# A gated delta net with a mixture of experts: a new order at the border of the last two stages, and the experts' sum on VectorE and GpSimd

## The chip, the core and the metric

The kernel runs on one core of one Trainium2 chip. The metric is the device time of the whole program in microseconds. PE is TensorE, DVE VectorE, ACT ScalarE, POOL GpSimd and SP the engine whose queue issues most transfers.

## The reference

The input has 8 x 1024 tokens of 128 features, float32. After a first layer (a gated delta net with 8 heads, which the change leaves alone) comes an MLP, and then a mixture of 8 experts of which the best two count for each token:

```python
x = x + h
m = rms_norm(x)
y = jnp.square(jax.nn.relu(m @ W_fc)) @ W_proj        # DFF = 512
...
probs = softmax(tokens @ gate_w.T); top2_w, top2_idx = top_k(probs, 2)
expert_out = silu(einsum('nh,edh->ned', flat, expert_w) + expert_b)   # 8 experts, 128 x 128
mixed = sum of the two chosen expert_out, weighted by top2_w
out = mixed @ combine_w.T ; x = x + out
```

`tokens` is the layer norm of the MLP's result.

## The kernel before

The 8192 tokens are 64 tiles of 128 (the partitions), 4 tiles are a group (GRP), and there are NG = 16 groups. The last two stages are written in one block, engine by engine. Each engine has a function `body(g, k)`, in which every statement is guarded by a lag: `within(g - 3)` means that in body g the engine does this step for group g - 3. `groups(eng, body, lag, n)` calls it for g from 0 to n + lag - 1, in the middle in a loop with two bodies. Within an engine the order of the statements is the order of execution; between engines semaphores (`wait`, `wait_ge`, `then_inc`) say when. Whatever stands behind a waiting instruction on its engine waits too.

**The MLP stage.** In body g SP loads group g (after `xs_sum` of group g - 2), and stores x1 and tT, the transposed normalised tokens, to memory. POOL squares (L1451), raises to a power (L1454, L1458), and forms the low half of tT, the split (L1462). DVE forms the low half of the MLP's input (L1527), scales (L1531), normalises the result, `t` (L1536), reduces the squares (L1542), adds the MLP's output for `x1` (L1557), takes its statistics (L1560 to L1568), sums two inputs (L1570) and copies the router's logits (L1573). PE does the projection of group g - 3 (L1676, 16 matmuls into bank 6), the first MLP matmuls of group g - 2 (L1684 to L1686, four banks), transposes of group g - 1 (L1691) and g - 4 (L1697), and logits of group g - 5 (L1703). ACT applies Relu (L1626) and Square (L1623) to the four banks of group g - 2, one after the other, and copies (L1634, L1639, L1640).

**Routing.** `shift(i)` (L1499, L1500), `expo(i)` on ACT and `route(i)` (L1506 to L1520, a chain of small operations in which each waits for the last) turn logits into the eight weights `wt` of every token, six of which are zero. Part 0 is the first 8 tiles, part 1 the other 56. Part 0 is done in bodies 16 to 18 of the MLP stage, part 1 behind it: `shift(1)` in front of the first mix, `route(1)` behind the mix of group 0.

**The expert stage.** For each tile t PE does eight matmuls of 512 columns (L1736 to L1739) into two banks, ACT applies Silu to both (L1658) into `act_o[j]`, POOL multiplies all eight experts with their weights (L1474, 128x1024, into `wtd[j]`), DVE sums over the experts (L1597) into `mix4`. PE transposes the mix of the group before (L1716, in front of tile j = 3), ACT copies it (L1649), PE multiplies with `combine_w` (L1723), DVE adds x1 (`residual`, L1588) and SP stores. There are four buffers `act_o` and four `wtd`, j = t mod 4: ACT may write tile t when POOL has read tile t - 4 (`e_wtd`), and POOL when DVE has read it (`e_mix`). The two stages have a border: each engine ends its `groups` of the MLP stage before it begins those of the experts, and PE waits in addition for the last Relu, the last low half and the last x1.

Of the kernel before, what the change touches and what calls it, by code (L numbers as in the profile page):

```python
# [70 lines left out]
def delta_moe(nc, x, Wq, Wk, Wv, Wb, Wa, A_log, dt_bias, Wg, o_norm_w, Wo, W_fc, W_proj,  # L71
# [14 lines left out]
    with ExitStack() as ctx:  # L86
# [1280 lines left out]

        GW = GRP * P
# [5 lines left out]
        with ExitStack() as c3:  # L1374
# [24 lines left out]
            act_o, wtd = ([cutt(EW) for _ in range(GRP)] for _ in range(2))  # L1399
# [7 lines left out]
            def _(sp):  # L1407
                def body(g, k):
# [8 lines left out]
                    if within(g - 5):  # L1417
                        sp.wait_ge(sem("m_split"), g - 4)
                        sp.dma_start(gsl(tT_d, g - 5), t4(tTs[1 - k])).then_inc(sem(f"tT_out{1 - k}"), 16)
                groups(sp, body, 5, NG)  # L1420

                def body(g, k):
                    if within(g):
                        if isinstance(g, int) and g < 3:
                            for n in ("tT_out", "x1_out"):
                                for p in ((k,) if g < 2 else (0, 1)):
                                    sp.wait_ge(sem(f"{n}{p}"), 16 if g < 2 else 8 * NG)
                        wait(sp, sem("e_hp"), 2 * GRP * (g - 1))
                        sp.dma_start(t4(tT4[k]), gsl(tT_d, g)).then_inc(sem(f"e_tT{k}"), 16)
# [11 lines left out]
            def _(pool):  # L1441
# [22 lines left out]
                groups(pool, body, 5, NG)  # L1464

                def body(g, k):
# [3 lines left out]
                    for j in range(GRP):  # L1470
# [3 lines left out]
                        g_.tensor_tensor(wtd[j].rearrange("p (e d) -> p e d", e=NE),  # L1474
                                         act_o[j].rearrange("p (e d) -> p e d", e=NE),
                                         c8(wt)[:, bass.ds(t, 1), :].rearrange("p a (e o) -> p (a e) o", o=1)
                                         .broadcast_to([P, NE, P]), ALU.mult).then_inc(sem("e_wtd"), 1)
                groups(pool, body, 0, NG)

            @b3.vector  # L1480
            def _(dve):
# [40 lines left out]
                def body(g, k):  # L1522
# [67 lines left out]
                def body(g, k):  # L1590
                    if within(g):
                        for j in range(GRP):
                            t = g * GRP + j
                            dve.wait_ge(sem("e_wtd"), t + 1)
# [182 lines left out]
```

## Time and profile before

| What | Value |
|---|---|
| Time, median of 3 runs | 2316.41 us (2315.86 to 2317.76) |
| Time of the profiled execution | 2318.02 us |
| Its span, first to last instruction | 2316.0 us |
| PE, DVE, ACT, POOL busy, over the span | 93%, 80%, 69%, 67% |
| Mean granted TensorE clock | 0.979 of full speed |

The span is shorter than the time by what lies around the program. Busy shares are means over stages that differ: the MLP stage begins at about 1969 us and the expert stage at about 2153 us, so the change touches only the last 350 us. A row of the timeline is a start (us from the span's start), a duration, the engine, the line and the operation; equal instructions in a row are merged (x4), and a bracket holds the idle time in front and what ended it.

### The profile page before, as it was taken

How to read it: one execution, taken by the hardware profiler on the slowest of the kernel's cores; microseconds unless marked ns; L12 is line 12 of the kernel's file. 1: busy time of each engine (PE TensorE's matmuls, PEld its weight loads, DVE VectorE, ACT ScalarE, POOL GpSimd, SP SyncE). 2: the span in 40 equal slices, each digit the busy share in tenths (PEclk: the TensorE clock that was granted, in tenths of full speed). 3: DMA queues.
4: the chain of work that ended last, by engine and by line, in shares of the span. 5: the costliest groups of instructions: out<-in, count | busy, mean ns of one | idle time of the engine just before them, and what ended most of it. 6: DMA issues, size and time to landing. Idle time of an engine off the chain costs nothing. (4 is left out here: it accounts for less than half of the span.)

```text
span 2316.0 us, 70000 instructions
## 1 busy us (share of the span) xinstructions
PE 2143.3 (93%) x24470; PEld 1827.5 (79%) x24470; DVE 1845.5 (80%) x3815; ACT 1592.9 (69%) x3210; POOL 1543.1 (67%) x1042
## 2 busy tenths in 40 slices
PE   6289999999999999999999999999999997688698
PEld 6168888888888888888888888888888886576354
DVE  7658888888888888888888888888888885577798
ACT  2467777777777777777777777777777773466375
POOL 5467677777777777766777777776777773344497
PEclk9989999999999999999999999999999999799799
DMA  6010000000000000000000000000000000333132
GB/s 204 29 33 14 26 25 25 25 25 27 30 30 26 25 25 25 25 25 25 25 25 25 25 25 25 25 25 25 25 25 25 25 27 7 87 109 87 53 88 86
DMA packets 117090, 88.93 MB, mean 38 GB/s; under 512 B 6602, under 2 KB 108114, under 8 KB 117043
## 3 DMA queue, kind: packets, MB, share of 16 engines
q1 hardware_dynamic: 108434, 84.12, 11.9%
q10 hardware_dynamic: 8448, 4.20, 0.6%
q8 instruction: 26, 0.43, 0.1%
q14 instruction: 22, 0.17, 0.0%
q0 software_dynamic: 160, 0.02, 0.0%
HBM read 67.07 MB, written 21.23 MB: 38 GB/s over the span
## 5 line engine op out<-in xcount | busy, mean ns | idle before, releaser
L672 PE MATMUL bank<-arena 128*128 128x128 f32 x7168 | 898.1, 273 | 1.8 <-ACT arena L917 1.5
L672 PEld LDWEIGHTS bank<-arena 128*128 128x128 f32 x7168 | 801.9, 178 | 26.1 <-ACT arena L1006 1.7
L905 ACT ACTIVATE arena<-bank 128x512 f32<-128x512 f32 (+1 forms) x768 | 447.1, 600 | 247.8 <-PE bank L672 164.8
L905 ACT ACTIVATE arena<-bank,wun 128x512 f32<-128x512 f32 x512 | 338.2, 689 | 41.5 <-PE bank L683 37.0
L1336 POOL TENSOR_TENSOR arena<-bI,arena 128x1024 f32<-128x1024 f32 x64 | 152.0, 2375 | 225.7 <-DVE arena L1220 225.7
L691 PE MATMUL bank<-arena 128*128 128x64 f16 x5632 | 248.7, 193 | 20.0 <-DVE arena L1207 12.4
L691 PEld LDWEIGHTS bank<-arena 128*128 128x128 f16 x5632 | 217.1, 98 | 57.1 <-DVE arena L1207 47.8
L700 PE MATMUL bank<-ident,arena 128*128 128x128 f32 x1536 | 226.2, 277 | 13.2 <-DVE arena L1182 6.3
L700 PEld LDWEIGHTS bank<-ident,arena 128*128 128x128 f32 x1536 | 178.6, 143 | 39.6 <-DVE arena L1182 6.5
L1323 POOL TENSOR_TENSOR rsc<-rsc,mhalf 128x8 f32<-128x8 f32 x64 | 104.7, 1636 | 152.2 <-DVE rsc L1177 152.2
L1280 POOL TENSOR_TENSOR arena<-arena,maskbd 128x512 f16<-128x512 f16 x128 | 147.9, 1156 | 86.0 <-ACT arena L990 86.0
L1151 DVE SCALAR_TENSOR_TENSOR arena<-arena,cur,bank 128x128 f32<-128x128 f32 x512 | 143.6, 343 | 50.2 <-PE bank L672 45.0
L913 ACT CAST arena<-bank 128x512 f16<-128x512 f32 x256 | 149.7, 586 | 42.2 <-PE bank L691 38.6
L1142 DVE SCALAR_TENSOR_TENSOR arena<-arena,cur,bank 128x128 f32<-128x128 f32 x512 | 143.7, 343 | 29.4 <-PE bank L672 29.4
L995 ACT CAST Tp<-bank 128x64 f16<-128x64 f32 x384 | 82.7, 215 | 116.9 <-PE bank L736 106.3
L917 ACT CAST arena<-bank 32x256 f16<-32x256 f32 (+1 forms) x320 | 130.1, 407 | 32.6 <-PE bank L691 27.0
L1220 DVE TENSOR_TENSOR_SCAN arena<-alb,bI 128x1024 f32<-128x1024 f32 x64 | 146.2, 2285 | 6.1 <-POOL bI L1299 3.6
L1209 DVE TENSOR_TENSOR arena<-bank,mask 128x512 f16<-128x512 f32 x128 | 88.5, 692 | 75.5 <-PE bank L691 75.5
L1102 DVE SCALAR_TENSOR_TENSOR arena<-bank,cur,arena 128x128 f32<-128x128 f32 x512 | 143.4, 343 | 2.9 <-PE bank L672 0.3
L1474 POOL TENSOR_TENSOR arena<-arena 128x1024 f32<-128x1024 f32 x64 | 120.1, 1905 | 35.9 <-ACT arena L1658 19.7
L1306 POOL TENSOR_TENSOR rk<-ksum,mhalf 128x8 f32<-128x8 f32 x64 | 104.7, 1636 | 53.2 <-DVE ksum L1119 53.2
L1318 POOL TENSOR_TENSOR arena<-arena 128x1024 f32<-128x1024 f32 x64 | 121.2, 1893 | 26.5 <-DVE arena L1142 26.5
(284 smaller groups left out, 5175.5 us busy)
## 6 DMA issues: line engine op xcount, KB each, us to landing
alb<-scratch_al SPq DMA_DIRECT2D x64, 512.0 KB, 3.8
arena<-in_L_attn_x SPq DMA_DIRECT2D x8, 512.0 KB, 3.8
scratch_hT<-arena ACTq DMA_DIRECT2D x16, 256.0 KB, 7.2
hT<-scratch_hT SPq DMA_DIRECT2D x64, 64.0 KB, 3.5
xt<-in_L_attn_x SPq DMA_DIRECT2D x64, 64.0 KB, 1.7
scratch_xp<-xpt SPq DMA_DIRECT2D x64, 64.0 KB, 1.6
arena<-in_L_attn_x SPq DMA_DIRECT2D x16, 256.0 KB, 2.9
arena<-scratch_xp SPq DMA_DIRECT2D x16, 256.0 KB, 3.4
```

Source lines behind the costliest of these rows:

```text
L672: ins = mm(ps(name, f)[:, j * P:j * P + P], lhs(h), rhs(h), start=(j == 0), stop=(j == HH - 1), skip_group_check=True)
L691: ins = mm(o[:, h * HP:(h + 1) * HP].rearrange("p (g c) -> p g c", c=BLK << lv), col(lhs)(h), halves(col(rhs)(h), lv, part), start=(h == 0 ...
L700: ins = nc.tensor.transpose(ps(name, f)[:, j * P:j * P + P], col(src)(h), ident[:])
L905: a_.activation(hh(dst, f), ps(name, f), func, scale=scale).then_inc(read(name), 1)
L913: ins = a_.copy(halves(dst, lv, part), src.rearrange("p (q c) -> p q c", c=s))
L917: ins = a_.copy(hv(dst)[rows, :, 2 * s * g + s * part:2 * s * g + s * (part + 1)], src.rearrange("p (h c) -> p h c", h=H)[rows, :, g * s:( ...
L1102: ins = v.scalar_tensor_tensor(hv(Rb)[:, h, :], ps("KS", f)[:, j * P:j * P + P], cur[q][:, 2 * H + h:2 * H + h + 1], hv(vbuf[q])[:, h, :], ...
L1142: ins = v.scalar_tensor_tensor(hv(Ob)[:, h, :], hv(Ob)[:, h, :], cur[q][:, H + h:H + h + 1], ps("PD", f)[:, j * P:j * P + P], ALU.mult, AL ...
L1151: ins = v.scalar_tensor_tensor(hv(St)[:, h, :], hv(St)[:, h, :], cur[q][:, 3 * H + h:3 * H + h + 1], ps("SU", f)[:, j * P:j * P + P], ALU. ...
L1220: v.tensor_tensor_scan(Eb, alb[:], bI[:], 0.0, ALU.mult, ALU.add).then_inc(sem("scan"), 1)
L1280: g.tensor_tensor(h4(hh(Nbd, f)), h4(hh(Nhi[p], f)), bcm(maskbd), ALU.mult).then_inc(sem("Nbd"), 1)
L1336: g.tensor_tensor(N32, bI[:], Eb, ALU.subtract).then_inc(sem("Ebn"), 1)
```

## The change

There are five edits.

1. PE's projection runs over j, the four banks of Square, in the outer loop, and waits for each Square by itself. Before it waited for all four.
2. DVE's L1536 becomes a `scalar_tensor_tensor` whose second tensor is the factor, spread over the columns.
3. PE, ACT and POOL have `expert` of group 0 inserted in front of body NG + 3 = 19 of the MLP stage (`drain`), and go on with group 1 behind it (`rest`). DVE keeps its order. SP loads tT of groups 0 and 1 in body 16.
4. POOL weights three experts (128x384) and adds them up (two additions of 128x128, each waiting for the operation in front). DVE adds the other five: per pair of tiles ten `scalar_tensor_tensor` of 128x128, which multiply an expert with its weight and add what there is, in turn for one tile and the other, each waiting for the one before of its tile.
5. ACT may write tile t when the mix of tile t - 4 is complete (`e_mix`) instead of when POOL has read it (`e_wtd`), since DVE reads `act_o` now.

```diff
+        def drain(eng, body, lag, last_body):
+            def with_last(g, k):
+                if isinstance(g, int) and g == NG + 3:
+                    last_body(0, 0)
+                body(g, k)
+            groups(eng, with_last, lag, NG)
+
+        def rest(eng, body, lag):
+            for g in range(1, 4):
+                body(g, g % 2)
+            with eng.Fori(4, NG - 3, 2) as g0:
+                body(g0, 0)
+                body(g0 + 1, 1)
+            for g in range(NG - 2, NG + lag):
+                body(g, g % 2)
...
@@ sync, the MLP stage's body and the experts' body
+                    if isinstance(g, int) and g == NG:
+                        for p in range(2):
+                            sp.wait_ge(sem(f"tT_out{p}"), 16)
+                            sp.dma_start(t4(tT4[p]), gsl(tT_d, p)).then_inc(sem(f"e_tT{p}"), 16)
                 groups(sp, body, 5, NG)
+                for n in ("tT_out0", "tT_out1", "x1_out0", "x1_out1"):
+                    sp.wait_ge(sem(n), 8 * NG)
...
@@ gpsimd, expert
                         pool.wait_ge(sem("e_act"), t * 2 + 2)
                         wait(pool, sem("e_mix"), t - GRP + 1)
-                        g_.tensor_tensor(wtd[j].rearrange("p (e d) -> p e d", e=NE),
-                                         act_o[j].rearrange("p (e d) -> p e d", e=NE),
+                        g_.tensor_tensor(wtd[j].rearrange("p (e d) -> p e d", e=NW),
+                                         act_o[j][:, 0:NW * P].rearrange("p (e d) -> p e d", e=NW),
...
+                        pool.wait_ge(sem("e_w3"), t + 1)
+                        g_.tensor_tensor(wtd[j][:, 0:P], wtd[j][:, 0:P], wtd[j][:, P:2 * P], ALU.add).then_inc(sem("e_s2"), 1)
+                        pool.wait_ge(sem("e_s2"), t + 1)
+                        g_.tensor_tensor(wtd[j][:, 0:P], wtd[j][:, 0:P], wtd[j][:, 2 * P:3 * P], ALU.add).then_inc(sem("e_wtd"), 1)
+                drain(pool, body, 5, expert)
+                rest(pool, expert, 0)
...
@@ vector
-                            ins = v.tensor_scalar(tg[:, j * P:j * P + P], x1g[k][:, j * P:j * P + P], mean[k][:, j:j + 1],
-                                                  rt[k][:, j:j + 1], ALU.subtract, ALU.mult)
+                            ins = v.scalar_tensor_tensor(tg[:, j * P:j * P + P], x1g[k][:, j * P:j * P + P], mean[k][:, j:j + 1],
+                                                         rt[k][:, j:j + 1].broadcast_to([P, P]), ALU.subtract, ALU.mult)
...
-                        for j in range(GRP):
+                        for j in range(0, GRP, 2):
...
-                            v.tensor_reduce(mix4[k][:, j * P:j * P + P], wtd[j].rearrange("p (e d) -> p d e", e=NE),
-                                            AX.X, ALU.add).then_inc(sem("e_mix"), 1)
+                            for e in range(NW, NE):
+                                for i in range(2):
+                                    if e == NW:
+                                        dve.wait_ge(sem("e_wtd"), t + i + 1)
+                                        acc = wtd[j + i][:, 0:P]
+                                    else:
+                                        dve.wait_ge(sem("e_acc"), (NE - NW - 1) * t + 2 * (e - NW - 1) + i + 1)
+                                        acc = mix4[k][:, (j + i) * P:(j + i + 1) * P]
+                                    ins = v.scalar_tensor_tensor(mix4[k][:, (j + i) * P:(j + i + 1) * P],
+                                                                 act_o[j + i][:, e * P:e * P + P],
+                                                                 c8(wt)[:, bass.ds(t + i, 1), e:e + 1].rearrange("p a e -> p (a e)"),
+                                                                 acc, ALU.mult, ALU.add)
...
@@ scalar, expert
-                            wait(act, sem("e_wtd"), t - GRP + 1)
+                            wait(act, sem("e_mix"), t - GRP + 1)
...
-                groups(act, body, 1, NG)
+                drain(act, body, 5, expert)
+                expo(1)
+                rest(act, expert, 1)
...
@@ tensor, the MLP stage's body
-                        pe.wait_ge(sem("m_h2"), NF * (g - 2))
                         wait(pe, sem("m_x1"), g - 3)
-                        for t in range(GRP):
-                            for j in range(NF):
+                        for j in range(NF):
+                            pe.wait_ge(sem("m_h2"), NF * (g - 3) + j + 1)
+                            for t in range(GRP):
```

The lines above moved by 37 in PE's part: L1676 is L1713 in the changed kernel, L1697 is L1734, L1703 is L1740, and L1736 to L1739 are L1773 to L1776. In front of the experts PE had, from the projection of the last group on (transpose, logits, transpose, the last two groups' logits, experts):

```order
L1676 MATMUL bank<-wpj,arena 128x128 x16
L1697 MATMUL bank<-ident,arena 128x128 x4
L1703 MATMUL bank<-gwT,arena 128x8 x4
L1697 MATMUL bank<-ident,arena 128x128 x4
L1703 MATMUL bank<-gwT,arena 128x8 x8
L1736 MATMUL bank<-ewh,arena 128x512
L1737 MATMUL bank<-ewl,arena 128x512
```

In the changed kernel there follow, behind the first transpose and logits, the 32 matmuls of expert group 0 (L1773 to L1776, the first and the last four are shown):

```order
L1713 MATMUL bank<-wpj,arena 128x128 x16
L1734 MATMUL bank<-ident,arena 128x128 x4
L1740 MATMUL bank<-gwT,arena 128x8 x4
L1773 MATMUL bank<-ewh,arena 128x512
L1774 MATMUL bank<-ewl,arena 128x512
L1775 MATMUL bank<-ewh,arena 128x512
L1776 MATMUL bank<-bpart,pick 128x512
...
L1776 MATMUL bank<-bpart,pick 128x512
L1734 MATMUL bank<-ident,arena 128x128 x4
L1740 MATMUL bank<-gwT,arena 128x8 x8
L1773 MATMUL bank<-ewh,arena 128x512
```

So the last transpose and the last logits moved behind a group of experts. On POOL the same place had, from the power of the last group on, two splits and then the experts' products (L1458 the power, L1462 the split, L1474 the product):

```order
L1458 TENSOR_TENSOR arena<-arena,mhalf 128x4
L1462 TENSOR_TENSOR arena<-arena 128x4x128 x2
L1474 TENSOR_TENSOR arena<-arena 128x1024 x8
L112 UNCONDITIONAL_BRANCH
L112 ISA
```

In the changed kernel (L1481 the power, L1485 the split, L1496 the product of three experts, L1501 and L1503 the two additions), with the first and the last of the four tiles of group 0:

```order
L1481 TENSOR_TENSOR arena<-arena,mhalf 128x4
L1485 TENSOR_TENSOR arena<-arena 128x4x128
L1496 TENSOR_TENSOR arena<-arena 128x384
L1501 TENSOR_TENSOR arena<-arena 128x128
L1503 TENSOR_TENSOR arena<-arena 128x128
...
L1503 TENSOR_TENSOR arena<-arena 128x128
L1485 TENSOR_TENSOR arena<-arena 128x4x128
L1496 TENSOR_TENSOR arena<-arena 128x384
```

The last split stands behind the twelve operations of expert group 0, and a tile is three operations where it was one.

## Rows read from the trace of the kernel before

**Rows 1.** Windows: length, busy us of PE, PEld, DVE, ACT, POOL, then clock, DMA.

```profile
2038.70:2049.50 10.80, 9.73 (x61) 8.27 (x61) 7.24 (x22) 5.97 (x12) 4.85 (x5) 0.84 0.37 110
...
2087.80:2097.00 9.20, 8.13 (x61) 6.66 (x61) 7.84 (x22) 6.08 (x12) 4.75 (x5) 1.00 0.40 114
...
2195.00:2278.00 83.00, 83.00 (x439) 45.94 (x438) 78.71 (x50) 59.39 (x90) 73.37 (x40) 0.99 0.33 95
```

**Rows 2.** The groups of instructions from 1860 us to the end.

```profile
L1597 DVE TENSOR_REDUCE arena<-arena 128x128 f32<-128x1024 f32 x64 | 121.2, 1935 | 11.0 <-POOL arena L1474 10.6
...
L1658 ACT ACTIVATE arena<-bank,wun 128x512 f32<-128x512 f32 x128 | 88.0, 688 | 39.8 <-PE bank L1739 36.1 <-POOL arena L1474 0.7
...
L1676 PE MATMUL bank<-wpj,arena 128*128 128x128 f32 x512 | 69.5, 301 | 20.3 <-ACT arena L1623 20.3
...
L1536 DVE TENSOR_SCALAR arena<-arena 128x128 f32<-128x128 f32 x64 | 35.4, 613 | 0.0
```

**Rows 3.** The timeline of VectorE and GpSimd: start, duration, engine, line.

```profile
1994.40 0.68 DVE L1570 TENSOR_TENSOR arena<-arena 128x512 f32<-128x512 f32 x1
...
2086.46 0.68 DVE L1570 TENSOR_TENSOR arena<-arena 128x512 f32<-128x512 f32 x1
...
2091.15 1.04 POOL L1451 TENSOR_TENSOR arena<-arena 128x512 f32<-128x512 f32 x1 [0.47 <-DMA arena<-scratch_xp]
...
2095.64 0.68 DVE L1570 TENSOR_TENSOR arena<-arena 128x512 f32<-128x512 f32 x1
...
2115.39 0.68 DVE L1570 TENSOR_TENSOR arena<-arena 128x512 f32<-128x512 f32 x1
```

**Rows 4.** The timeline of TensorE over the last MLP groups.

```profile
2118.92 0.38 PE L1684 MATMUL bank<-arena,wfh 128*128 128x512 f16 x1
...
2124.39 3.84 PE L1676 MATMUL bank<-wpj,arena 128*128 128x128 f32 x32 [1.04 <-ACT arena L1623]
...
2133.53 3.84 PE L1676 MATMUL bank<-wpj,arena 128*128 128x128 f32 x32 [1.48 <-ACT arena L1623]
```

**Rows 5.** The timeline of VectorE and TensorE at the border and the end.

```profile
2137.40 0.69 DVE L1557 TENSOR_TENSOR arena<-arena,bank 128x512 f32<-128x512 f32 x1 [4.10 <-PE bank L1676]
...
2151.59 0.62 DVE L1499 TENSOR_REDUCE arena<-arena 128x56 f32<-128x448 f32 x1
...
2159.79 1.94 DVE L1597 TENSOR_REDUCE arena<-arena 128x128 f32<-128x1024 f32 x1 [6.93 <-POOL arena L1474]
...
2168.05 0.60 DVE L1506 TENSOR_REDUCE arena<-arena 128x56 f32<-128x448 f32 x1
...
2181.84 0.63 DVE L1520 TENSOR_TENSOR arena<-arena 128x448 f32<-128x448 f32 x1
...
2190.31 1.12 PE L1716 MATMUL bank<-ident,arena 128*128 128x128 f32 x4 [13.62 <-DVE arena L1597]
...
2306.47 1.87 DVE L1597 TENSOR_REDUCE arena<-arena 128x128 f32<-128x1024 f32 x1
```

**Rows 6.** GpSimd and VectorE where they meet: timeline rows, and L1292's own view.

```profile
1954.69 1.64 POOL L1323 TENSOR_TENSOR rsc<-rsc,mhalf 128x8 f32<-128x8 f32 x1 [1.81 <-DVE rsc L1177]
...
1956.40 1.90 POOL L1329 TENSOR_TENSOR arena<-arena,rsc 128x1024 f32<-128x1024 f32 x1
...
1958.33 1.23 DVE L1182 TENSOR_TENSOR arena<-arena 128x1024 f32<-128x1024 f32 x1 [2.43 <-POOL arena L1329]
...
1958.34 1.48 POOL L1292 TENSOR_TENSOR xt<-xt,tab 128x128 f32<-128x128 f32 x1
...
L1292 POOL TENSOR_TENSOR xt<-xt,tab x64: 391/402/1479, 184.8 to 1958.3; 128x128 f32<-128x128 f32 x64
...
2173.03 1.55 DVE L1514 TENSOR_TENSOR arena<-arena 128x448 f32<-128x448 f32 x1
...
2177.89 0.62 DVE L1514 TENSOR_TENSOR arena<-arena 128x448 f32<-128x448 f32 x1
```

**Rows 7.** The timeline of VectorE in the stage before the two.

```profile
1022.76 1.12 DVE L1151 SCALAR_TENSOR_TENSOR arena<-arena,cur,bank 128x128 f32<-128x128 f32 x4
```

More of the change, by code:

```diff
@@ L1398, in delta_moe @@
             PARTS = ((0, 2 * GRP), (2 * GRP, T))
-            act_o, wtd = ([cutt(EW) for _ in range(GRP)] for _ in range(2))
+            act_o = [cutt(EW) for _ in range(GRP)]
+            NW = 3
+            wtd = [cutt(NW * P) for _ in range(GRP)]
             mix4, tT4, x14, ot4 = (pair(GW) for _ in range(4))
@@ L1419, in body @@
                         sp.dma_start(gsl(tT_d, g - 5), t4(tTs[1 - k])).then_inc(sem(f"tT_out{1 - k}"), 16)
+                    if isinstance(g, int) and g == NG:
+                        for p in range(2):
+                            sp.wait_ge(sem(f"tT_out{p}"), 16)
+                            sp.dma_start(t4(tT4[p]), gsl(tT_d, p)).then_inc(sem(f"e_tT{p}"), 16)
                 groups(sp, body, 5, NG)
+                for n in ("tT_out0", "tT_out1", "x1_out0", "x1_out1"):
+                    sp.wait_ge(sem(n), 8 * NG)
                 def body(g, k):
                     if within(g):
[L1424 to L1429, printed above, removed]
+                        if not isinstance(g, int) or g > 1:
+                            wait(sp, sem("e_hp"), 2 * GRP * (g - 1))
+                            sp.dma_start(t4(tT4[k]), gsl(tT_d, g)).then_inc(sem(f"e_tT{k}"), 16)
                     wait(sp, sem("e_ot"), g - 1)
@@ L1463, in body, with expert @@
                                          ).then_inc(sem("m_split"), 1)
-                groups(pool, body, 5, NG)
-                def body(g, k):
+                def expert(g, k):
                     if isinstance(g, int) and g * GRP in (PARTS[0][0], PARTS[1][0]):
@@ L1591, in body @@
                     if within(g):
-                        for j in range(GRP):
+                        for j in range(0, GRP, 2):
                             t = g * GRP + j
-                            dve.wait_ge(sem("e_wtd"), t + 1)
                             if j == 0:
                                 wait(dve, sem("e_mTp"), g - 1)
-                            v.tensor_reduce(mix4[k][:, j * P:j * P + P], wtd[j].rearrange("p (e d) -> p d e", e=NE),
-                                            AX.X, ALU.add).then_inc(sem("e_mix"), 1)
+                            for e in range(NW, NE):
[10 more added lines that the diff above has]
+                                                                 acc, ALU.mult, ALU.add)
+                                    ins.then_inc(sem("e_acc" if e < NE - 1 else "e_mix"), 1)
                             if j == 2 and within(g - 1):
@@ L1642, in body @@
                         expo(0)
-                groups(act, body, 5, NG)
-                expo(1)
                 def mix_out(c):
@@ L1649, in mix_out, with expert @@
                     a_.copy(mixT, bank[5][:, :]).then_inc(sem("e_mT"), 1)
-                def body(g, k):
+                def expert(g, k):
                     if within(g):
@@ L1671, in body @@
                     if within(g - 3):
[L1672 removed]
                         wait(pe, sem("m_x1"), g - 3)
[L1674 to L1675 removed]
+                        for j in range(NF):
+                            pe.wait_ge(sem("m_h2"), NF * (g - 3) + j + 1)
+                            for t in range(GRP):
                                 ins = mm(bank[6][:, t * P:t * P + P], h2[:, j * GW + t * P:j * GW + (t + 1) * P], wpj[:, j, :],
[L1677 removed]
+                                         start=(j == 0 and t == 0), stop=(j == NF - 1 and t == GRP - 1), skip_group_check=True)
                         ins.then_inc(sem("m_pj"), 1)
@@ L1705, in body @@
                         ins.then_inc(sem("m_lgp"), 1)
-                groups(pe, body, 5, NG)
-                pe.wait_ge(sem("m_relu"), NF * NG)
-                pe.wait_ge(sem("m_mTl"), NG)
-                pe.wait_ge(sem("m_x1"), NG)
                 def mixed(c, kc):
@@ L1725, in combine, with expert @@
                     ins.then_inc(sem("e_op"), 1)
-                def body(g, k):
+                def expert(g, k):
                     if within(g):
                         pe.wait_ge(sem(f"e_tT{k}"), 8 * (g - k) + 16)
+                        if isinstance(g, int) and g == 0:
+                            pe.wait_ge(sem("m_relu"), NF * NG)
+                            pe.wait_ge(sem("m_mTl"), NG)
                         for j in range(GRP):
@@ L1746, in body @@
                         combine(g - 1)
-                groups(pe, body, 1, NG)
+                drain(pe, body, 5, expert)
+                pe.wait_ge(sem("m_x1"), NG)
+                rest(pe, expert, 1)
         end_program()
```

6 lines of the change are left out of this document (2 added, 4 removed).

## The prediction

> **What bounds the kernel now.** I read the busy time of the engines by stage first, then the groups of instructions of the last 456 us, then each engine's instructions in order of time. Two stages are touched: the MLP stage (from about 1969 us of the span) and the expert stage (from about 2153 us). In the expert stage's steady part TensorE is busy all of the time, 83.00 us of 83.0, at a granted clock of 0.99; VectorE is busy 78.71 and GpSimd 73.37 of it, and ten groups fit into it, 8.28 us each [rows 1]. So that part is bound by TensorE, with little room on VectorE and GpSimd. In the MLP stage a group with full clock takes 9.2 us with TensorE busy 8.13, and a group with 0.84 of the clock takes 10.8 with 9.73 busy [rows 1]. What ends TensorE's idle time there is the last Square of ScalarE: 20.3 us in front of the projection's matmuls [rows 2].
>
> Those 20.3 us are not free to take, since a second ring runs beside that one. The load of group g waits for the sum L1570 of group g-2, and that sum stands on VectorE behind the reduction of group g's squares. In rows: L1570 at 2086.46, the squares on GpSimd at 2091.15 (4.69 later, most of it the transfer), L1570 again at 2095.64: 9.18 us for one turn [rows 3]. From 1994.40 to 2115.39 the kernel makes 12 such turns, 10.08 us each [rows 3]. Taking TensorE's wait away can bring a turn to about 9.2, not to TensorE's 8.1.
>
> At the border, x1 of the last group is formed at 2137.40 [rows 5]. From there the shift over the other 56 tiles stands at +14.2 (2151.59), the first mix of the experts at +22.4 (2159.79), the second routing from +30.7 (2168.05) to +45.0 (L1520 at 2181.84), and TensorE resumes at +52.9 (2190.31) [rows 5].
>
> **The change, part by part.** *The projection waits square by square* (also the loop order by j). TensorE's waits of 1.04 and 1.48 us in front of it go [rows 4]: after 3.9 us of other matmuls the first three Squares are long done. In the ring of loads this allows 9.2 us a turn instead of 10.08; transfers vary and the clock at 0.84 makes TensorE itself need 9.7 [rows 1], so I take 9.5. Gain 12 x 0.58 = 7.0. Bounds: 12 x 0.9 = 11, and nothing, if the ring's transfers take up the slack. Behind the last load the stage drains: the matmuls of group 14 began at 2118.92, 3.5 us after the last sum began at 2115.39 [rows 3, 4], where 1.4 would do (0.6 of the sum, 0.7 of the low half, 0.1): 2.1 us, and the two waits of 1.04 and 1.48. That is 4.6. To be rounded: x1 of the last group comes 12 us earlier, 2125.4. Bounds 5 and 17.
>
> *TENSOR_SCALAR becomes SCALAR_TENSOR_TENSOR* (L1536). It averages 613 ns for 128 columns [rows 2], where an operation of that size that meets nobody takes 1.12 us for four [rows 7]. The new form reads two SBUF tensors, and that kind is held up by GpSimd as well (below). I cost it at nothing; VectorE waits for the squares behind it. If GpSimd did not hold it up, it would give at most 4 x 0.3 = 1.2 us a group of VectorE's time, which the wait for the load covers; without that cover it would be 12 x 1.2 = 14 us.
>
> *Experts of group 0 in front of the last two bodies, loads of groups 0 and 1 earlier.* TensorE gets 32 expert matmuls, about 7 us, where it waited for x1, the first routing and t (+0 to +9); its load was 2 us of wait before and is now long done. They must be paid by somebody's delay: ScalarE's eight Silu (0.69 us each [rows 2]) stand in front of its last copies and end at about +8.9, before t is there (+9.7), so they delay nothing; ScalarE loads its table two more times, in idle time. GpSimd weights the four tiles (from +7.9, the end of the first routing, to about +15.2) in front of the last split; the stores and loads behind that split are needed 10 us later. So the shift over 56 tiles starts at +12.7, not +14.2. The big step comes behind it: mix(0) does not wait for experts, and starts at +14.0 instead of +22.4. Its 20 operations take 5.2 us by themselves (0.26 apart, as four in 1.12 [rows 7]), about 6.8 beside GpSimd; second routing from +20.8. It took 14.3 us, of which L1514 shows 1.55 in one place and 0.62 in the other [rows 6]; with the two operations next to it some 3 us of it are such holds. With shorter GpSimd operations I take 12.6. Routing ends at +33.4, that is 2158.8, instead of 45.0.
>
> *Five experts on VectorE, three on GpSimd.* GpSimd: 128x128 takes 0.40 us (median), 128x1024 1.90, hence 128x384 about 0.83; an operation that waits for the one in front starts 0.07 behind its end (1954.69 + 1.64, then 1956.40) [rows 6]. A tile: 0.83 + 0.40 + 0.40 + 2 x 0.07 = 1.77, less 0.03 overlap to the next: 1.74; a group 7.0, where it was 4 x 1.87. VectorE: 20 x 0.26 + 0.6 for the residual = 5.8, where it was 4 x 1.93 + 0.6 [rows 2]. By busy time alone both get faster. But the operation that VectorE had, a reduction with one input, ran beside GpSimd unhindered (1935 ns mean with GpSimd busy [rows 2]), and the new one has two inputs in SBUF. What such a pair does is in the trace: GpSimd's 128x128 takes 0.391 at least and 1.48 us where it began 0.01 behind a VectorE TENSOR_TENSOR of two SBUF inputs (1958.33, 1.23 long): it got its turn 1.07 behind the other's start. And L1514, two SBUF inputs, takes 1.55 us with GpSimd at work and 0.62 without [rows 6].
>
> The Trainium skill, page "SBUF — State Buffer", section "Who interferes with whom", states it as a rule: a VectorE instruction with two SBUF inputs and a GpSimd instruction that reads SBUF exclude one another, for the whole instruction. By that rule the sum below goes with P = 9.3 and 2303 us; without it P would be TensorE's 8.28 and 2290 us; the trace agrees with the rule.
>
> So while GpSimd runs, VectorE gets in between two of its operations, one each (its read needs 0.13 of the 0.2 us between them). A pair of tiles is 6 GpSimd operations in 3.5 us and 10 of VectorE. The new wait of ScalarE (for e_mix, not e_wtd) closes a ring: pair A is mixed while GpSimd weights pair B: 6 of VectorE's in 3.5 us, the others alone, done at 4.4. Then ScalarE may refill the first tile: two Silu, 1.3 us; GpSimd starts at 5.6. VectorE mixes pair B from 4.4: five alone, five between GpSimd's, done at 8.8; GpSimd has weighted pair A again at 9.1, which is where the ring began. The residual adds some 0.2. P = 9.3 us a group instead of 8.28. Queued behind the waiting VectorE operations are the residual and with it the stores; behind ScalarE's wait are TensorE's banks.
>
> **Sum.** Routing ends at 2158.8; mix(1) and the refill of group 2 by ScalarE and GpSimd take 7.3 until mix(2) starts (2.4 + 1.3 + 2 x 1.74 + waits); 13 groups follow; the last group's two pairs take 7.5, and from there to the end it is 7.7 as before (the last mix ends at 2308.34 of 2316.0 [rows 5]). Span = 2158.8 + 7.3 + 7.5 + 7.7 + 13 P = 2181.3 + 13 P = 2302.2. The profiled execution has 2.0 us around its span (2318.02 and 2316.0) and is 1.6 slower than the median: add 0.4. **2302.6 us**, 0.6% less than 2316.4. What this measurement can tell from no change is 0.2%, 4.6 us.
>
> **The rivals.** (1) *TensorE stays the bound*, P = 8.28: GpSimd and VectorE would have to slip past each other. For it: only 5.2 of VectorE's 8.3 us and 7.0 of GpSimd's are busy, and the part of a 128-column operation that excludes the other is 0.13 us. Against it: the ring of waits leaves no slack. 2181.7 + 107.6 = **2289**; chance 0.20. (2) *The other sign: VectorE and GpSimd take turns entirely.* Place: the steady expert groups. If VectorE gets no turn while GpSimd has work, P = 7.0 + 5.2 + 0.6 = 12.8, and the time is **2348**. It is slower than before by over 0.2% from P = 10.7 on. For it: every one of VectorE's new operations waits for a semaphore, and one that comes 0.1 late misses its gap. Against it: L1514 got its turn between two GpSimd operations. Chance 0.17. (3) *In between*, P from 9.9 to 10.7, because TensorE with idle time is granted 0.84 of its clock, as in the MLP groups [rows 1], and then itself needs 9.8, or a turn is missed now and then: about **2315**; 0.13. (4) *The ring of loads stays at 10.08*: 7 us more, **2310**; 0.05. The forecast, P 8.9 to 9.8 and an offset of 8 to 16 us, has the rest, 0.45; its own range is 2293 to 2313.
>
> **Chances.** Faster by over 0.2% (under 2311.8): 0.45 less a little, 0.20, and part of (4): 0.69. Within 0.2%: most of (3) and the edges, 0.13. Slower (over 2321.0): (2) and an edge, 0.18. The range from 2285 to 2322 leaves out (2) and little else.
>
> **What would show it.** In the changed kernel's trace: no idle time in front of the projection's matmuls, and turns of the load ring of 9.2 to 9.7 us; the last x1 near 2125; second routing ended near 2159; GpSimd's 128x384 near 0.83 and 128x128 near 0.40, some longer; VectorE's new operation 0.34 alone and 0.5 to 0.8 in the mean beside GpSimd, with idle time released by GpSimd; an expert group of 9.3 us, and TensorE idle for about 1 us in each, released by ScalarE. A group of 8.3 us would prove the exclusion harmless, one over 10.7 that VectorE's turns are fewer than one for each GpSimd operation. The prediction is wrong above all if P is, since each 0.1 us of it is 1.3 us.

## The result, and the profile after

The changed kernel takes 2331.43 us (median of 4 runs, 2329.02 to 2332.19), the kernel before beside it 2316.24 us (4 runs, 2315.86 to 2317.76). The ratio is 1.0063, 95% interval 1.0045 to 1.008: 0.6% slower, where 0.6% faster was forecast. The profiled execution took 2332.19 us, its span is 2330.5 us.

The MLP stage and the border came out within about 2 us of the forecast. The groups of instructions of the kernel after, over the last 470 us (columns: busy us and mean ns, then idle us in front of them by what ended it):

```profile
L1631 DVE SCALAR_TENSOR_TENSOR arena<-arena 128x128 f32<-128x128 f32 x320 | 130.3, 477 | 30.1 <-POOL arena L1503 30.1
L1693 ACT ACTIVATE arena<-bank,wun 128x512 f32<-128x512 f32 x128 | 84.8, 687 | 86.6 <-PE bank L1776 45.9 <-DVE arena L1631 39.0
L1713 PE MATMUL bank<-wpj,arena 128*128 128x128 f32 x512 | 66.2, 291 | 12.5 <-DVE arena L1584 11.5 <-ACT arena L1660 1.1
...
L1496 POOL TENSOR_TENSOR arena<-arena 128x384 f32<-128x384 f32 x64 | 57.8, 903 | 60.2 <-ACT arena L1693 56.2 <-DVE arena L1631 3.6 <-issue 0.2
L1773 PE MATMUL bank<-ewh,arena 128*128 128x512 f16 x128 | 53.0, 414 | 26.1 <-DMA arena<-scratch_tT 15.9 <-ACT arena L1693 10.2
```

ScalarE's last Square (L1660) now ends 1.1 us of idle time before the projection; the 20.3 us of [rows 2] have become 12.5, nearly all released by VectorE's x1 of the group before (L1584), because TensorE now arrives early. The last line has the larger news: TensorE waits 15.9 us for the load of the transposed rows, `scratch_tT`, where it waited 2.1 us before. The line of the kernel before:

```profile
L1736 PE MATMUL bank<-ewh,arena 128*128 128x512 f16 x128 | 50.1, 391 | 2.1 <-DMA arena<-scratch_tT 2.1
```

The border, VectorE's timeline of the kernel after (start, duration, engine, line, as in [rows 5]):

```profile
2126.85 0.69 DVE L1584 TENSOR_TENSOR arena<-arena,bank 128x512 f32<-128x512 f32 x1 [2.27 <-PE bank L1713]
...
2140.21 0.62 DVE L1526 TENSOR_REDUCE arena<-arena 128x56 f32<-128x448 f32 x1
...
2141.80 6.70 DVE L1631 SCALAR_TENSOR_TENSOR arena<-arena 128x128 f32<-128x128 f32 x20
2148.42 0.60 DVE L1533 TENSOR_REDUCE arena<-arena 128x56 f32<-128x448 f32 x1
...
2160.30 0.62 DVE L1547 TENSOR_TENSOR arena<-arena 128x448 f32<-128x448 f32 x1
2160.84 5.33 DVE L1631 SCALAR_TENSOR_TENSOR arena<-arena 128x128 f32<-128x128 f32 x20
2166.09 0.68 DVE L1615 TENSOR_TENSOR arena<-bank,arena 128x512 f32<-128x512 f32 x1
2168.10 0.76 DVE L1631 SCALAR_TENSOR_TENSOR arena<-arena 128x128 f32<-128x128 f32 x1 [1.32 <-POOL arena L1503]
```

x1 of the last group forms 10.6 us earlier than in [rows 5], the second routing ends at 2160.9 instead of 2182.5. The loss lies behind: the residual (L1615, one per group) stands at 2166.09 for the first group and at 2322.22 for the last but one, 14 turns of 11.15 us, where TensorE set 8.28 before [rows 1]. The windows of that part (length, busy us of PE, PEld, DVE, ACT, POOL, then clock, DMA), after:

```profile
2178.95:2290.26 111.31, 92.89 (x439) 47.34 (x440) 90.34 (x211) 58.62 (x91) 68.78 (x119) 0.92 0.25 71
```

No engine is busy all of the time: 10 groups take 111.3 us, TensorE works 92.9 of them, VectorE 90.3. This is a ring of waits. Most of the turns alternate between short and long, and the timeline of all engines shows one pair of them, after:

```profile
2202.07 0.68 DVE L1615 TENSOR_TENSOR arena<-bank,arena 128x512 f32<-128x512 f32 x1
...
2202.77 0.39 SPq L1455 DMA_DIRECT2D arena<-scratch_x  x1
...
2203.36 0.40 SPq L1457 DMA_DIRECT2D out<-arena  x1
...
2204.32 0.39 SPq L1452 DMA_DIRECT2D arena<-scratch_tT  x1
...
2207.97 0.39 PE L1773 MATMUL bank<-ewh,arena 128*128 128x512 f16 x1 [2.48 <-DMA arena<-scratch_tT]
...
2208.90 0.63 PE L1776 MATMUL bank<-bpart,pick 97*128 97x512 bf16 x1
...
2210.36 0.68 DVE L1615 TENSOR_TENSOR arena<-bank,arena 128x512 f32<-128x512 f32 x1
...
2212.23 0.83 POOL L1496 TENSOR_TENSOR arena<-arena 128x384 f32<-128x384 f32 x1 [4.83 <-ACT arena L1693]
...
2216.33 8.90 DVE L1631 SCALAR_TENSOR_TENSOR arena<-arena 128x128 f32<-128x128 f32 x19 [1.08 <-POOL arena L1503]
2225.16 0.68 DVE L1615 TENSOR_TENSOR arena<-bank,arena 128x512 f32<-128x512 f32 x1
```

Read it as two things. First, the load of the next transposed rows (L1452) goes out only after the x1 load and the output store, and these wait for the residual at 2202.07; it lands so late that TensorE has stood still for 2.48 us, and its next matmuls take 0.63 us instead of 0.38. The granted clock in the 3.1 us behind that wait is 0.50, the level of 1.2 GHz, while the mean over the ten groups is 0.92. Second, 19 mixing operations take 8.90 us, where 20 of them took 5.33 us at 2160.84; GpSimd was idle then until 2164.72, and it was GpSimd's product, not VectorE, that was held up from there on (2.14 us instead of 0.83). The window behind the wait, and the product:

```profile
2208.40:2211.50 3.10, 3.10 (x9) 1.07 (x8) 2.63 (x9) 0.91 (x2) 0.00 (x0) 0.50 0.00 0
```

```profile
2164.72 2.14 POOL L1496 TENSOR_TENSOR arena<-arena 128x384 f32<-128x384 f32 x1 [6.77 <-ACT arena L1693]
```

The two causes were told apart by experiment.

### The profile page after: what moved, and what is told of

The parts are those of the page before. It is cut to its first block and busy times, and to the rows that moved or that the text cites. A ratio compares the mean times of both kernels' runs of the same rounds, so it can differ in the third digit from the quotient of the medians.

```text
span 2330.5 us, 70796 instructions
## 1 busy us (share of the span) xinstructions
PE 2152.6 (92%) x24470; PEld 1824.6 (78%) x24470; DVE 1847.8 (79%) x4071; ACT 1591.3 (68%) x3212; POOL 1539.6 (66%) x1170
## 5 line engine op out<-in xcount | busy, mean ns | idle before, releaser
L672 PEld LDWEIGHTS bank<-arena 128*128 128x128 f32 x7168 | 802.2, 178 | 26.1 <-ACT arena L1006 1.7
L905 ACT ACTIVATE arena<-bank,wun 128x512 f32<-128x512 f32 x512 | 337.8, 688 | 41.2 <-PE bank L683 36.6
L1631 DVE SCALAR_TENSOR_TENSOR arena<-arena 128x128 f32<-128x128 f32 x320 | 130.3, 477 | 30.1 <-POOL arena L1503 30.1
L1693 ACT ACTIVATE arena<-bank,wun 128x512 f32<-128x512 f32 x128 | 84.8, 687 | 86.6 <-PE bank L1776 45.9
```

The costliest lines, as they stand in the source:

```text
L672: ins = mm(ps(name, f)[:, j * P:j * P + P], lhs(h), rhs(h), start=(j == 0), stop=(j == HH - 1), skip_group_check=True)
L905: a_.activation(hh(dst, f), ps(name, f), func, scale=scale).then_inc(read(name), 1)
L1631: ins = v.scalar_tensor_tensor(mix4[k][:, (j + i) * P:(j + i + 1) * P], act_o[j + i][:, e * P:e * P + P], c8(wt)[:, bass.ds(t + i, 1), e:e ...
```

## The experiments

All times are medians, each beside the kernel before on the same chip (2315.8 to 2316.9 us). A turn is the distance between residuals in the steady part of the profiled run; for the changed kernel and mix_only, whose turns vary, it is the mean of all 14.

| kernel | us | ratio to before, 95% interval | turn, us |
|---|---|---|---|
| changed kernel | 2331.43 | 1.0063, 1.0045 to 1.008 | 11.15 |
| a_sp | 2317.59 | 1.0002, 0.9993 to 1.0012 | 10.02 |
| a_sp_b8 | 2330.94 | 1.0056, 1.0039 to 1.0073 | 10.9 |
| a_sp_lean | 2286.74 (one run) | | 8.28 |
| border | 2301.88 | 0.9936, 0.9919 to 0.9953 | 8.27 |
| resid_mid | 2319.15 | 1.0012, 1.0003 to 1.0022 | 10.1 |
| a_sp_psum | 2291.63 | 0.9893, 0.9877 to 0.991 | 8.27 |
| a_late | 2316.90 | 1.0007, 0.9997 to 1.0017 | 9.46 and 10.18 in turn |
| mix_only | 2353.91 | 1.0161, 1.0144 to 1.0178 | 11.4 |
| psum_only | 2305.78 | 0.9953, 0.9936 to 0.997 | 8.3 and 10.3 to 12.2 in turn |
| proj_only | 2305.72 | 0.9957, 0.9941 to 0.9974 | 8.27 |
| border_ts | 2302.27 | 0.9942, 0.9925 to 0.9958 | 8.27 |
| mid_psum | 2291.70 | 0.9889, 0.9873 to 0.9906 | 8.3 |

**a_sp: SyncE's order alone.**

```diff
-                    wait(sp, sem("e_ot"), g - 1)
-                    if within(g):
-                        sp.dma_start(t4(x14[k]), gsl(x1_d, g)).then_inc(sem(f"e_x1{k}"), 16)
-                    if within(g - 2):
...
-                groups(sp, body, 2, NG)
+                    wait(sp, sem("e_ot"), g - 2)
+                    if within(g - 1):
+                        sp.dma_start(t4(x14[1 - k]), gsl(x1_d, g - 1)).then_inc(sem(f"e_x1{1 - k}"), 16)
+                    if within(g - 3):
...
+                groups(sp, body, 3, NG)
```

> The changed kernel with SyncE's queue alone re-ordered: in the expert stage the x1 load and the output store of a group are issued one body later, so that the load of the next group's transposed rows no longer stands behind the wait for a residual that now comes after all 20 mixing operations. Theory A (late load behind that wait sets the turn): a group's turn falls from 11.15 us to about 9.3 us, 14 turns give about 24 us, so about 2306 us, and TensorE's 2.5 us wait on that load's landing at a group's first matmul disappears. Theory B (GpSimd and VectorE slow each other and ScalarE waits for the mixing to free its tiles; the load's wait only fills slack): the turn stays at about 11 us and the time at about 2331 us, within 4 us, although the load is early.

Measured: 2317.6 us, 13.8 less than the changed kernel. TensorE's wait for the load is gone, as Theory A has it, but the turn went to 10.02 and not to 9.3. Neither theory had the number: the late load is one cause, and behind it stands another. The window and VectorE's timeline in a_sp:

```profile
2198.31:2278.48 80.17, 67.92 (x352) 35.91 (x352) 80.17 (x170) 45.19 (x73) 57.06 (x96) 1.00 0.27 78
```

```profile
2198.31 0.68 DVE L1615 TENSOR_TENSOR arena<-bank,arena 128x512 f32<-128x512 f32 x1
2198.91 9.50 DVE L1631 SCALAR_TENSOR_TENSOR arena<-arena 128x128 f32<-128x128 f32 x20
2208.34 0.68 DVE L1615 TENSOR_TENSOR arena<-bank,arena 128x512 f32<-128x512 f32 x1
```

VectorE is busy 80.17 of 80.17 us: it has become the bound, with 20 operations in 9.50 us.

**a_sp_b8: deeper buffers on top** (`act_o` and `wtd` have 8 buffers; the waits of ScalarE and GpSimd read `t - 2 * GRP + 1`).

> The kernel of the run before with eight instead of four buffers of expert outputs and weighted rows, so that ScalarE may run a group's pairs further ahead of the mixing. Theory A: the load was the bound and with it gone the turn is set by VectorE's 20 mixing operations and residual, about 9.3 us; more buffers bring at most 1 us a turn: 2292 to 2306 us. Theory B (ring of buffers between ScalarE, GpSimd and VectorE): the run before stays near 2331 us and this one falls, by 14 times 1 to 2 us, to 2303 to 2317 us.

Measured: 2330.9 us, 13.4 slower than a_sp. Both theories said faster. The timeline of a_sp_b8 (its lines are one higher; L1751 are the transposes of the mixed rows) shows why:

```profile
2216.06 0.66 PE L1751 MATMUL bank<-ident,arena 128*128 128x128 f32 x4 [1.66 <-DVE arena L1632]
...
2219.44 0.98 POOL L1497 TENSOR_TENSOR arena<-arena 128x384 f32<-128x384 f32 x1 [1.69 <-ACT arena L1694]
...
2221.66 5.24 DVE L1632 SCALAR_TENSOR_TENSOR arena<-arena 128x128 f32<-128x128 f32 x9 [1.08 <-POOL arena L1504]
...
2226.95 0.66 PE L1751 MATMUL bank<-ident,arena 128*128 128x128 f32 x4 [2.40 <-DVE arena L1632]
```

TensorE's program puts the transposes of a group's mixed rows in front of the next group's fourth tile. So the fourth tile waits for VectorE's last mixing operation; from the transposes it takes 3.38 us until GpSimd can start on it, 2.22 until VectorE can, and 5.24 for the rest of the mixing, which brings the next transposes: 10.89 us. The additional buffers do not open this ring. They let GpSimd work on the following tiles while VectorE is in the ring's last part, which slows just that part: in the 5.16 us before the residual at 2226.82 VectorE starts 9 mixing operations beside a GpSimd busy 4.36 us, in a_sp, in the same time before the residual at 2208.34, 12 beside 3.52 us.

**a_late: that ring opened** (on a_sp_b8: transposes after the fourth tile, the product with them one tile later, ScalarE's copy between them moved along; TensorE's part is shown).

```diff
-                            if j == 2 and within(g - 1):
+                            if j == 0 and within(g - 2):
+                                combine(g - 2)
+                            if j == 3 and within(g - 1):
                                 mixed(g - 1, 1 - k)
-                            if j == 3 and within(g - 1):
-                                combine(g - 1)
```

> The kernel with SyncE's new order and eight buffers, turn 10.9 us, in which TensorE now transposes the mixed rows of a group after all four tiles of the next group (they stood after the third), and combines them one tile later still. Theory E (the ring there is: mixed rows, transposes on TensorE, the fourth tile behind them, ScalarE, GpSimd, then the second pair on VectorE: 3.1 + 2.2 + 5.2 us and waits): with the ring opened the turn falls from 10.9 us to what VectorE needs beside GpSimd, 9.6 to 10.2 us, so 2308 to 2320 us against 2331. Rival (VectorE slowed further by GpSimd running ahead is all of it, no ring): it stays at 10.9 us and 2331 us.

Measured: 2316.9 us, 14.0 below a_sp_b8, the turns 9.46 and 10.18 us alternately. Theory E holds. And it gains nothing on a_sp, since in both VectorE works without a gap (78.59 of 78.59 us here).

**a_sp_lean: GpSimd's share taken away** (8 of 128 columns weighted and summed; the waits stay).

> The first kernel of this batch with GpSimd's weighting and sum of the three experts cut to 8 columns of the 128, so most of their contribution is left out of the output; every wait stays. Theory A with contention as the rest: VectorE's mixing operation falls from 477 ns toward the 0.4 us that it takes alone, and the turn to TensorE's 8.3 to 8.6 us, about 2290 to 2296 us. Theory B: the same fall, but then the kernel with the full three experts is slower than this by 2.5 us a turn, 35 us; by Theory A by at most 1 us a turn, 14 us.

Measured: 2286.7 us, 3 us below the range given, turn 8.28, VectorE's operation 336 to 367 ns. With GpSimd busy only 21.2 of 66.3 us TensorE is the bound; the full three experts cost 1.7 us a turn over this, between the 1 us of Theory A and the 2.5 us of Theory B. So what is left after the late load is GpSimd's work, and it costs more than the late load did. This run takes away two things at once, the time that GpSimd itself needs in the chain and what it does to VectorE; the next run takes away only the second.

**a_sp_psum: the running sum in PSUM.** The same operations by number and size, other operands:

```diff
-                                        acc = mix4[k][:, (j + i) * P:(j + i + 1) * P]
-                                    ins = v.scalar_tensor_tensor(mix4[k][:, (j + i) * P:(j + i + 1) * P],
+                                        acc = bank[4 + 3 * k][:, (j + i) * P:(j + i + 1) * P]
+                                    ins = v.scalar_tensor_tensor((mix4[k] if e == NE - 1 else bank[4 + 3 * k])[:, (j + i) * P:(j + i + 1) * P],
```

> The kernel with SyncE's new order, whose turn is 10.02 us with VectorE without a gap; now the running sum of the five experts is kept in a PSUM bank, so that three of each five mixing operations read one SBUF tensor and one PSUM tensor, one (the first) still two SBUF tensors, and the last writes SBUF. Theory C (VectorE's operations are held up by GpSimd because they read two SBUF tensors): the 20 operations fall from 9.5 us to 7.0 to 8.0 us, the turn to 8.3 to 8.7 us, and the time to 2292 to 2301 us. Theory D (GpSimd holds up any VectorE operation that touches SBUF, or a ring of waits through TensorE sets the turn): the turn stays at 9.6 us or more, 2312 to 2318 us.

Measured: 2291.6 us, turn 8.27: Theory C. Every number is slightly better than its range: the 20 operations take about 6.5 us by their rows in the steady part, where 7.0 to 8.0 was said. One line's own view for both kernels (duration min/median/max in ns), first a_sp in its steady part, then a_sp_psum:

```profile
L1631 DVE SCALAR_TENSOR_TENSOR arena<-arena x161: 333/607/914, 2197.8 to 2277.9; 128x128 f32<-128x128 f32 x161
```

```profile
L1631 DVE SCALAR_TENSOR_TENSOR bank<-arena,bank x192: 341/348/356, 2142.7 to 2281.2; 128x128 f32<-128x128 f32 x192
L1631 DVE SCALAR_TENSOR_TENSOR bank<-arena x64: 349/429/1247, 2141.1 to 2279.6; 128x128 f32<-128x128 f32 x64
L1631 DVE SCALAR_TENSOR_TENSOR arena<-arena,bank x64: 333/340/343, 2144.2 to 2281.7; 128x128 f32<-128x128 f32 x64
```

Of the 256 operations with one operand in PSUM none took over 356 ns, beside a GpSimd that was busy 61.5 of 74.2 us. The 64 that still read two SBUF tensors took up to 1247, although they write PSUM like the 192, and the 64 that write SBUF again took 343 at most. So for this operation the hold belongs to the two SBUF operands that are read, not to where the result goes. In the window TensorE is busy all of the time again, and VectorE has 14 us to spare:

```profile
2199.50:2273.69 74.19, 74.19 (x396) 41.00 (x395) 59.95 (x190) 53.64 (x81) 61.46 (x109) 1.00 0.32 92
```

**psum_only: the same two lines on the changed kernel**, SyncE's order as it was.

> The changed kernel with the running sum in PSUM and nothing else: the load of the next transposed rows still stands on SyncE behind the residual that comes after all 20 mixing operations. If that late load is a bound of its own, two groups form a ring: last mix of a group, residual and the two transfers in front of the load (2.2 us), the load (3.6), TensorE's group (8.3), ScalarE and GpSimd (2.6), the second pair and residual (4.1): 20.8 us for two groups, 10.4 a turn, so 2314 to 2322 us. If the late load only filled slack that VectorE's holds had made, the turn is 8.3 us as with SyncE's new order and the time 2290 to 2296 us.

Measured: 2305.8 us, between the two: the late load costs 14.2 us here, as it did with the sum in SBUF (13.8), but not the 22 or more that the ring of two groups was estimated at. The profiled execution was the slowest of the four, 2313.9 us, so its turns are longer than those of the median, by some 0.6 us each if all of the 8.1 us lie in them (an estimate). In its waits TensorE stands 12.6 us for the load in 7 places between 2178 and 2290; two turns together take 18.6 to 20.4 us, of which one is always 8.3 us, TensorE's pace.

**resid_mid: the residual back between the two pairs** (`if j == 2` becomes `if j == 0` on VectorE).

> The changed kernel with the residual of the group before put between the two pairs of the mixing on VectorE, near where it stood before the change, and nothing else. SyncE then sees that residual 10 mixing operations earlier, so its load of the next transposed rows goes out earlier, as in the run with SyncE's own order changed. If the late load was one cause, this gives the same turn of about 10.0 us and 2316 to 2321 us; if the gain of that run came from something else in SyncE's new order, this stays at 2331 us.

Measured: 2319.2 us, turn 10.1. One character on another engine does what SyncE's new order did. Together with a_sp this shows the cause: it is when the residual is done, and not how SyncE's program is written.

**border and proj_only, mix_only: the parts alone.** Border is the changed kernel with the old mixing; proj_only and mix_only are the kernel before with one part each. For proj_only that is:

```diff
-                        pe.wait_ge(sem("m_h2"), NF * (g - 2))
...
-                        for t in range(GRP):
-                            for j in range(NF):
+                        for j in range(NF):
+                            pe.wait_ge(sem("m_h2"), NF * (g - 3) + j + 1)
+                            for t in range(GRP):
```

> The border's new order, the projection's new order and the merged scalar operations alone; the mixing of the experts is that of the kernel before (one product of all eight on GpSimd, one sum over experts on VectorE). Both theories: the border's gain stands, since the last residual of the group stage and the routing came within 2 us of where they were forecast. A turn of the expert stage returns to the 8.28 us of TensorE's loop: 2290 to 2302 us. If instead the border's order itself costs the expert stage something (a later first group), 2305 us or more.

> The kernel before with the projection's new order and its waits square by square alone. If the projection carries the border's gain, the last x1 forms 10 to 13 us earlier and the time is 2303 to 2307 us. If most of the gain of 14.5 us comes from the experts of group 0 in front of the last bodies, it is 2309 us or more.

> The kernel before with the five/three mixing alone (its waits and the residual's new place with it); border, projection and scalar operations as before. If the parts add up, this costs what the changed kernel has over the run with the border's part alone: 2316 + 29 = 2345 us, 2340 to 2350. If the mixing costs this much only behind the new border, less: 2325 to 2335 us.

Measured: border 2301.9, proj_only 2305.7, mix_only 2353.9 us. The projection brings 10.1 us; its last x1 stands at 2124.60, 12.8 us earlier than before. The rest of the border's part is 3.8 us by the medians, which come from different chips and whose intervals overlap; in the profiled executions the first residual stands 4.0 us earlier in border than in proj_only (2171.07 and 2175.02). The mixing costs 37.8 us in the kernel before and 29.5 in the new border. So the parts do not add up: expected for mix_only were 2340 to 2350. In the profiled executions the mixing brings the first residual of the expert stage 2.9 us forward in the old border (2187.78 before, 2184.93 in mix_only) and 5.0 us in the new one (2171.07 in border, 2166.09 after), and the 14 turns behind it take 159.9 us in mix_only and 156.1 after, against 118.1 without it in both. Together that is 5.9 us of the 8.3 by the medians; these profiled executions themselves differ by 5.8 us (36.9 and 31.1 us for the mixing), so it is all of their difference. Why the turns of mix_only are the longer ones is left open.

**border_ts: the scalar operation in its old form**, in the kernel of border.

> The run with the border's part alone, with the scalar operation of the normalisation back in the form with two scalars (one SBUF tensor read). In that run four of them in the new form (two SBUF tensors read) took 6.05 us beside GpSimd's 128x1024 products at the place where the last normalisations stand. If the hold by two SBUF inputs is real, four take 1.1 to 2.0 us there and the time falls by 1 to 4 us, to 2298 to 2301 us; if the form makes no difference, four take 6 us again and the time is 2302 us.

Measured: 2302.3 against 2301.9 us, no difference, and the expectation of 1.1 to 2.0 us for the four operations was wrong. The rows of both, first border, then border_ts:

```profile
2132.44 6.05 DVE L1557 SCALAR_TENSOR_TENSOR arena<-arena 128x128 f32<-128x128 f32 x4
```

```profile
2133.80 5.88 DVE L1557 TENSOR_SCALAR arena<-arena 128x128 f32<-128x128 f32 x4
```

Both forms are slow beside GpSimd's 128x1024 products, which begin 0.16 us behind them, though the old one reads a single SBUF tensor. In the same two traces four that met no GpSimd operation took 1.14 us (border, 2121.10) and 1.12 us (border_ts, 2122.38).

**mid_psum: both causes taken away, three lines of the changed kernel.**

> The changed kernel with both causes taken away in few lines and SyncE's order untouched: the running sum in PSUM, and the residual between the two pairs of the mixing. If these two are all the causes, the turn is TensorE's 8.28 us and the time that of the run with the running sum in PSUM and SyncE's new order, 2289 to 2294 us, below the kernel before by 1.0 to 1.2%. If the residual's place costs something of its own when VectorE is quick (it waits there for TensorE's product of the group before), the turn is 8.5 us or more and the time 2295 to 2300 us.

Measured: 2291.7 us, ratio 0.9889 (0.9873 to 0.9906), as a_sp_psum. This is the version to keep: 1.1% faster than before and 1.7% faster than the change as made.

## Why the prediction was wrong

By its own sum, span = routing ended + 7.3 + 13 P + 7.5 + 7.7:

- *Routing ended at 2158.8*: measured 2160.9, 2.1 us more. Its steps hold: x1 of the last group 2126.85 (2125.4 said), turns of the load ring 9.0 to 9.9 (9.2 to 9.7) and 9.34 in the mean (9.5), shift at +13.4 (+12.7), mix(0) at +15.0 (+14.0), 20 operations 6.70 us (6.8), second routing from +21.6 (+20.8). Its sign "no idle time in front of the projection's matmuls" did not come: 12.5 us of it remain, 11.5 of them ended by x1 of the group before.
- *7.3 until mix(2) starts*: 2168.10 less 2160.84 is 7.3. That it fits so well is partly luck: mix(2) begins when GpSimd has finished one tile, not the two of the sum (2 x 1.74), but that tile took 3.2 us, since its product was held up (2.14 us instead of 0.83).
- *P = 9.3*: measured 11.2 (mix(2) starts at 2168.10, the last group's at 2313.80, 13 turns). **This is the step that failed**: 13 x 1.9 = 24.8 of the 28.3 us by which the span was missed.
- *7.5 and 7.7*: 8.4 and 8.3, together 1.5 us more.

P failed in two places. The sentence was: "Queued behind the waiting VectorE operations are the residual and with it the stores". It stops one step short. The residual moved from behind the third tile to behind all four, and on SyncE's queue the x1 load and the store that wait for it stand in front of the load of the next transposed rows. The prediction had TensorE wait about 1 us a group for ScalarE; of its 26.1 us of idle time in front of a group's matmuls (L1773) the load ended 15.9 and ScalarE 10.2. The late load undone on SyncE (a_sp) gives 13.8 us, on VectorE (resid_mid) 12.3, with the sum in PSUM (psum_only against a_sp_psum) 14.2: about 1 us a turn, by two separate edits, one of them on two kernels. Part of it comes by way of TensorE's clock, which is 1.00 in the windows of a_sp and resid_mid and 0.92 in the changed kernel's, where TensorE is busy 9.3 us a group instead of 8.5; how much of the 1 us that is was not separated.

The rest is the size of the hold. "6 of VectorE's in 3.5 us, the others alone" gave a mixing of 8.8 us for a group and 9.3 with the ring; a_sp shows 9.50 for the 20 operations and 10.02 for the turn. The mechanism was the right one: the VectorE operations that read two SBUF tensors are held while GpSimd works, and those with one in PSUM are not. Its size was taken 0.7 us too small, 13 x 0.7 = 9 us. One term of it can be read: a tile of GpSimd was put at 1.74 us and takes 1.90 in a_sp (products at 2204.96 and 2206.86), since its 128x128 operations take 0.45 us there and not 0.40; how much of the 0.7 us that explains, no run shows. That the ring also runs through TensorE, with the transposes in front of the fourth tile, was overlooked as well; a_sp_b8 and a_late show it, but in the changed kernel's buffering VectorE is without a gap anyhow once the load is early, so it set nothing there.

Of the rivals, (1) had its sum right for a kernel without the hold: 2289 said, 2291.6 measured for a_sp_psum. (2), that the two engines take turns entirely, P = 12.8, is not what happened: VectorE still got in. (3), P of 9.9 to 10.7, is where a_sp stands, with 2317.6, but its reason is not the one given: TensorE's clock there is 1.00. In the changed kernel the clock did fall, as (3) has it, but behind the waits for the late load, and the turn of 11.2 lies above its range. The chance for slower, 0.18, was too low because (2) was held to be the only way to it. Rival (4) did not come.

The edit of the scalar operation was costed at nothing: border_ts shows no difference from border (2302.3 and 2301.9 us). The hold of operations with two SBUF inputs, on which the sum was built, is what a_sp_psum shows. The Trainium skill, page "SBUF — State Buffer", section "Who interferes with whom", also lists `tensor_scalar` among the operations that can take the pair of ports shared with GpSimd, in a two-port mode; the 5.88 us in border_ts agree with it, and I had not used it when I wrote that expectation. That this mode is what holds it there, no run shows.

## What to carry to other kernels

When an operation moves on its engine, follow its semaphore to every queue that waits for it, and there to the last thing queued behind that wait: the load that is late next may have nothing to do with the data moved. Before work is split between VectorE and GpSimd, look at where its operands lie, and keep one of VectorE's two inputs in PSUM if both engines are to run at once; here that was worth 26 us for the same operations. And when deeper buffers make a kernel slower, look for an instruction on an in-order engine that joins the end of one group to the middle of the next.

## What was not expected of the hardware

- A TENSOR_SCALAR of one SBUF tensor (128x128, f32) is held beside GpSimd as the form with two is: four took 5.88 us beside 128x1024 products, the form with two tensors 6.05, and four that met nobody 1.12 and 1.14. The longest single one took 1.93 us (border_ts) and 1.98 (border), about as long as one of the products.
- The hold runs both ways: GpSimd's 128x384 takes 884 ns on average in the steady part of a_sp and 826 in that of a_sp_psum, and in the changed kernel one took 2.14 us while VectorE's 20 operations ran at their own pace.
- After TensorE had stood for 2.48 us in the changed kernel, nine of its next matmuls took 0.49 to 0.63 us instead of 0.38, at a granted clock of 0.50 from 2208.40 to 2211.50; it was 1.00 in the 3 us before the wait (2202 to 2205) and again from 2212 on. In the window of a_sp, where TensorE's longest wait is 1.5 us, it is 1.00 throughout.
